# Second FFN product of a MetaFormer layer as three fp32r products of split halves, with loads of X five steps later

### What is the reference?

```python
x = x + conv_ref(ln_c(x), w1, b1, w2, b2)         # norm over channels, gates from a pooled mean, max of two affine maps
t = to_tokens(x)
v = ln_t(t)                                       # norm of each token
weights = v @ wr + br                             # router
_, idx = top_k(weights, 2048); sel = v[idx[:2047]]
h = gelu_tanh(sel @ w1 + b1)                      # 256 -> 1024
y = (h @ w2 + b2) * weights[idx]                  # 1024 -> 256: the second product
t = t + (zeros.at[idx].set(y) + v)
```

### What was edited?

`w2` is split into `w2_hi` and `w2_lo` (fp32r) at the start, as `w1` already was. The output of gelu is split too: ScalarE computes gelu twice, once rounded to fp32r into `g_hi`, once in float32 back into the PSUM bank; VectorE then subtracts `g_hi` from the bank into `g_lo`. The second product becomes `g_hi*w2_hi + g_lo*w2_hi + g_hi*w2_lo`: per step 12 fp32r matmuls of 256 columns where there were 4 float32 ones. TensorE waits for VectorE's `s_glo` where it waited for ScalarE's `s_g`, for the bank and for the second product. In VectorE's order the subtraction stands in the middle of each step. The loads of X stand five steps later in SyncE's order.

```diff
-          CV=-50, N2=-48.5, CVd=2.5, LX=-62, N2M=-29.5, TK=-27, TKd=1.4, ZS=-27.5, ZSd=1.5, RANK=-15.8,
+          CV=-50, N2=-48.5, CVd=2.5, LX=-57, N2M=-29.5, TK=-27, TKd=1.4, ZS=-27.5, ZSd=1.5, RANK=-15.8,
...
-        w2 = sb("w2", [P, HB, C], F32)
-        g = [sb(f"g{r}", [P, CHUNK], F32) for r in range(G_RING)]
+        w2_hi = sb("w2_hi", [P, HB, C], F32R)
+        w2_lo = sb("w2_lo", [P, HB, C], F32R)
+        g_hi = [sb(f"g_hi{r}", [P, CHUNK], F32R) for r in range(G_RING)]
+        g_lo = [sb(f"g_lo{r}", [P, CHUNK], F32R) for r in range(G_RING)]
...
                 if s >= 2 or -1 in p.offsets:
-                    pe.wait_ge(s_g, STEPS * p.b + s - 1)
+                    pe.wait_ge(s_glo, STEPS * p.b + s - 1)
...
             def second_product(b, q, s):
                 h, f, r = s % HB, s // HB, g_place(q, s)
-                pe.wait_ge(s_g, STEPS * b + s + 1)
+                pe.wait_ge(s_glo, STEPS * b + s + 1)
...
-                    m = nc.tensor.matmul(y_ps[half][:, (i % 2) * C:(i % 2 + 1) * C], g[r][:, tokens(i, P)],
-                                         w2[:, h, :], start=False, stop=(h == HB - 1), skip_group_check=True)
+                    for n, (g, w) in enumerate(((g_hi, w2_hi), (g_lo, w2_hi), (g_hi, w2_lo))):
+                        m = nc.tensor.matmul(y_ps[half][:, (i % 2) * C:(i % 2 + 1) * C],
+                                             g[r][:, tokens(i, P)], w[:, h, :], start=False,
+                                             stop=(h == HB - 1 and n == 2), skip_group_check=True)
...
-                        nc.scalar.activation(g[g_place(p.q, s)][:], bank[:], ACT.Gelu_apprx_tanh,
+                        nc.scalar.activation(g_hi[g_place(p.q, s)][:], bank[:], ACT.Gelu_apprx_tanh,
+                                             bias=fb1[:, h:h + 1])
+                        nc.scalar.activation(bank[:], bank[:], ACT.Gelu_apprx_tanh,
                                              bias=fb1[:, h:h + 1]).then_inc(s_g, 1)
...
+                nc.vector.tensor_copy(w2_hi[:], w2_raw)
...
+                nc.vector.tensor_tensor(w2_lo[:], w2_raw, w2_hi[:].bitcast(F32), ALU.subtract)
...
                 for s in range(STEPS):
                     for job in p.jobs("DVE", 2 * s):
                         stage(p, job)
+                    if ffn:
+                        dve.wait_ge(s_g, STEPS * p.b + s + 1)
+                        r = g_place(p.q, s)
+                        nc.vector.tensor_tensor(g_lo[r][:], h_ps[s % 2][:], g_hi[r][:].bitcast(F32),
+                                                ALU.subtract).then_inc(s_glo, 1)
                     if s % HB == 1 and (0 if s > HB else -1) in p.offsets:
```

More of the change, by code:

```diff
@@ L256, in metaformer_kernel @@
         s_g = sem("s_g")
+        s_glo = sem("s_glo")
         s_mm2 = sem("s_mm2")
@@ L336, in metaformer_kernel @@
         w1_raw = stage_area[:, 0:HALVES * H].rearrange("p (h m) -> p h m", h=HALVES)
+        w2_raw = stage_area[:, HALVES * H:HALVES * H + HB * C].rearrange("p (h c) -> p h c", h=HB)
         ones_sq = stage_area[:, 6 * H:6 * H + P]
@@ L355, in _ @@
             sp.dma_start(w1_raw, ffn_w1.rearrange("(h p) m -> p h m", p=P)).then_inc(s_wload, DMA)
-            sp.dma_start(w2[:], ffn_w2.rearrange("(h p) m -> p h m", p=P)).then_inc(s_wload, DMA)
+            sp.dma_start(w2_raw, ffn_w2.rearrange("(h p) m -> p h m", p=P)).then_inc(s_wload, DMA)
             sp.wait_ge(s_zero, 2)
@@ L920, in period @@
             def period(p):
+                ffn = 0 in p.offsets
                 if p.full:
```

### What does the profiler show before the change?

How to read it: one execution, slowest core, us unless ns; L and a number is a source line. 1 busy time by engine, 2 the same in 40 slices (tenths; PEclk the granted TensorE clock), 3 DMA queues, 4 the chain that set the end, 5 groups by cost and what they waited for, 6 DMA issues and landing times.

```text
span 4767.6 us, 83820 instructions
## 1 busy us (share of the span) xinstructions
PE 4401.7 (92%) x27204; PEld 3665.8 (77%) x27204; DVE 2967.9 (62%) x8881; ACT 2286.7 (48%) x4162; POOL 1526.2 (32%) x1541
## 2 busy tenths in 40 slices
PE   3499999999999999999999999999999999999989
PEld 2378777778777778777777878778777778878877
DVE  4766666666666666666666666666666666666531
ACT  2355554445554445554455554445544445555422
POOL 0232233332233332233332243332233332233331
PEclk8699999999999999999999999999999999999999
DMA  4443343443343443343443343443343443343221
GB/s 134 138 131 128 119 147 121 142 145 128 116 147 123 145 144 129 119 148 123 141 145 129 119 146 128 136 145 127 118 146 125 142 145 129 119 147 129 95 89 36
DMA packets 436395, 615.36 MB, mean 129 GB/s; under 512 B 42704, under 2 KB 314770, under 8 KB 435884
## 3 DMA queue, kind: packets, MB, share of 16 engines
q1 hardware_dynamic: 362156, 473.69, 31.3%
q0 software_dynamic: 73728, 135.56, 7.8%
HBM read 339.41 MB, written 337.64 MB: 142 GB/s over the span
## 4 chain that ended last, share of the span: by engine, by line
PE 80%; DMA 8%; DVE 4%; issue 3%; ACT 3%; SPq 1%; POOL 1%; DVEq 0%; ACTq 0%; POOLq 0%
PE psum L590 32%; PE psum L575 28%; PE psum L454 12%; DMA rows<-x_table 4%; DMA T<-x_tokens 4%; PE psum L539 3%; PE psum L489 2%; PE psum L588 1%; ACT un L653 1%; POOL x_table L421 1%; DVE branch L819 1%; DVE X L825 1%; DVE stats L769 1%; PE psum L476 1%; PE psum L500 1%
## 5 line engine op out<-in xcount | busy, mean ns | idle before, releaser
L590 PE MATMUL psum<-w,g 128*128 128x256 f32 x8192 | 1975.2, 381 | 0.0
L590 PEld LDWEIGHTS psum<-w,g 128*128 128x128 f32 x8192 | 1530.2, 190 | 242.2 <-issue 17.9
L667 ACT ACTIVATE g<-psum,fb 128x512 f32<-128x512 f32 x1024 | 702.7, 686 | 1632.4 <-PE psum L575 1632.0
L433 POOL DMA_INDIRECT out<-y_out,row_id x512 | 500.7, 978 | 2683.5 <-DVE y_out L915 2556.9
L421 POOL DMA_INDIRECT x_table<-T,index x1024 | 1024.3, 1000 | 554.5 <-issue 554.5
L575 PE MATMUL psum<-xs_hi,w_hi 128*128 128x512 f32 x2048 | 965.1, 471 | 7.4 <-issue 7.4
L575 PE MATMUL psum<-xs_hi,w_lo 128*128 128x512 f32 x2048 | 822.7, 402 | 0.0
L575 PE MATMUL psum<-xs_lo,w_hi 128*128 128x512 f32 x2048 | 821.5, 401 | 0.0
L819 DVE SCALAR_TENSOR_TENSOR branch<-psum,coef,branch 128x512 f32<-128x512 f32 x512 | 362.7, 749 | 736.3 <-ACT branch L646 735.9
L629 ACT ACTIVATE T<-T,offset,rstd 128x256 f32<-128x256 f32 x1024 | 528.4, 592 | 0.0
L769 DVE BATCH_NORM_STATS2 stats<-T 128x6 f32<-128x256 f32 x1024 | 358.2, 412 | 211.6 <-DMA T<-x_tokens 211.0
(11 more groups left out here) (117 smaller groups left out, 3445.7 us busy)
## 6 DMA issues: line engine op xcount, KB each, us to landing
T<-x_tokens SPq DMA_DIRECT2D x256, 512.0 KB, 6.0
X<-x SPq DMA_DIRECT2D x256, 512.0 KB, 4.4
out<-T SPq DMA_DIRECT2D x256, 512.0 KB, 3.6
rows<-x_table SPq DMA_DIRECT2D x128, 520.0 KB, 3.8
x_table<-T,index POOLq DMA_INDIRECT x1024
out<-y_out,row_id POOLq DMA_INDIRECT x512, 3.6
T<-ffn_w SPq DMA_DIRECT2D x1, 1024.0 KB, 5.4
w<-ffn_w SPq DMA_DIRECT2D x1, 1024.0 KB, 7.8
```

The lines of the kernel that those rows point to most:

```text
L433: pool.indirect_dma_start(out, IndirectOffsetOnAxis(ap=row_id[r][:, i:i + 1], axis=0), y_out[r][:, i, :], None, bounds_check=ROWS - 1, oob ...
L590: m = nc.tensor.matmul(y_ps[half][:, (i % 2) * C:(i % 2 + 1) * C], g[r][:, tokens(i, P)], w2[:, h, :], start=False, stop=(h == HB - 1), sk ...
L667: nc.scalar.activation(g[g_place(p.q, s)][:], bank[:], ACT.Gelu_apprx_tanh, bias=fb1[:, h:h + 1]).then_inc(s_g, 1)
```

### What were the times without the change?

| | |
|---|---|
| time, median of 3 runs | 4773.16 us (4766.62 to 4779.44) |
| profiled execution: its own time, its span | 4769.39 us, 4767.6 us |
| TensorE matmul busy | 4401.7 us (92%), 27204 instructions |
| VectorE busy | 2967.9 us (62%) |
| ScalarE busy | 2286.7 us (48%) |
| share of PE in the chain that ended last | 80% (second product L590 32%, first product L575 28%) |
| DMA in that chain | 8% (chosen rows 4%, token tiles 4%) |
| granted TensorE clock, mean | 0.966 |
| TensorE idle before the flips of X (L454) | 125.1 us, of it 95.0 us until VectorE's X (L825) |

### What happened to the run time?

New time over old: 1.0325, so slower.

| | before | changed |
|---|---|---|
| time, median | 4776.3 us (4766.6 to 4781.0, 4 runs) | 4926.9 us (4915.6 to 4950.7, 4 runs) |
| ratio | | 1.0325, 95% interval 1.0283 to 1.0367 |
| span of the profiled execution | 4767.6 us | 4913.8 us |
| TensorE matmul busy | 4401.7 us, 92% | 4250.5 us, 87% |
| VectorE busy | 2967.9 us, 62% | 3601.6 us, 73% |

What follows compares the result with a forecast made beforehand. The prediction took TensorE to bound the kernel, 92% busy with 80% of the chain of waits. It summed 4773 - 235 (product) - 95 (late X) + 140 (added work) = 4583 us, range 4400 to 4790.

Steps and rivals of the forecast that it cites:

- the charge for the added work: Gelu and subtraction ahead of branch and X work: 0.5 us per chunk of X plus VectorE's waits, together about 140 us.
- room in sum: ScalarE and VectorE, each step: can take 700 us more each, VectorE rising to about 78%.
- hide the latency: Second product, each step: comes two steps after gelu, which mostly hides the delay from VectorE's waits; no separate size.
- The forecast's own case for a slower kernel: Subtraction waits in VectorE's order; TensorE stalls 0.5 us each step, 510 us, rest gives back 330: 4950 us; slower 0.20.
- The split product: Second FFN product, each step: 1.73 us becomes 1.50, saving 0.23, over 1024 steps 235 us of TensorE's time.
- The late loads of X: SyncE's queue, once per image: X issued five steps later no longer holds it; 3 us an image, about 95 us gained.

### Why was the prediction wrong?

It forecast 4583 us (4400 to 4790), faster with 76%. The change made the kernel slower, 4927 us against 4776.

**The main cause.** The split of g (the output of gelu, cut into a high and a low half), a second gelu on ScalarE and a subtraction on VectorE in each of 1024 steps, costs 342 us: with both left out and the twelve fp32r matmuls and the late loads kept, the kernel took 4584.6 us. It costs this because the period of an image is not set by TensorE's total. It has two parts: the time to the index, at which VectorE writes where the chosen tokens are scattered to (in step 18 of the 32, counted from the start of step 0), and some 69 us behind it. Over seven traces:

| kernel | time us | index us | period us | period less index |
|---|---|---|---|---|
| changed, without the split of g | 4585 | 68.6 | 137.7 | 69.1 |
| changed, second gelu only (one run) | 4638 | 70.5 | 139.3 | 68.8 |
| before, X loaded late | 4711 | 72.9 | 141.2 | 68.3 |
| before | 4773 | 73.0 | 142.9 | 69.9 |
| changed, subtraction only (one run) | 4780 | 75.5 | 143.8 | 68.3 |
| changed | 4927 | 79.1 | 148.4 | 69.3 |
| changed, X loaded early | 5062 | 82.2 | 153.6 | 71.4 |

The time rises with the index, and what follows it stays within 68.3 to 71.4 us. The late loads alone leave the index where it was and take 1.6 us out of what follows. What fills that part is not the same in all seven. In the five kernels with late loads TensorE waits for the chosen rows in every image, 141 to 267 us in all. In the two with early loads it hardly does (25 and 33 us), GpSimd has 1 to 2% of the chain, and stalls behind SyncE's order lengthen steps 21 to 25 instead. With the split the index comes 10.5 us later (68.6 to 79.1), and the period grows by 10.7 us, which over 32 images is 342 us.

**The step that failed: the charge for the added work, 140 us.** It measured 342 us, 202 of the 344 us by which the forecast was off; the other 142 are gains that came out smaller (108 for the product, 34 for the late loads). The argument was that ScalarE and VectorE have room in sum (VectorE 62% busy before, forecast at 78%, which is 80% over the forecast's own 4583 us, and measured at 73%) and that two steps between gelu and product hide the latency. The second half is right: TensorE almost never waited for the subtraction itself, as its users in the changed kernel show (line of the subtraction, who waited for it: us, times):

```profile
who waited for it (us, times):
  PEld psum L579: 17.6, 9
  PEld psum L592: 0.9, 1
  PEld psum L595: 0.4, 1
  PE psum L579: 0.3, 1
```

What waited was the rest of VectorE's list, and TensorE behind it. In steps 0 to 17 TensorE sat idle 0.0 us an image in the kernel before and in the changed kernel without the split, and 6.7 us with the split (mean of 24 images): 3.9 us until VectorE's top-k counts, 1.3 us until its sums for the gates, 1.6 us until its branch and X work. The forecast named the last of these alone. The granted clock in these steps was 0.981 with the split and 0.998 without it, by an estimate from these figures another 1.3 us. Together that is 8.0 of the 9.2 us by which steps 0 to 17 are longer (75.3 against 66.1); the rest was not traced.

VectorE's busy share does not tell where this happens. Windows of one period of the changed kernel (us, busy and instructions of PE, PEld, DVE, ACT, POOL, granted clock, DMA share, GB/s), about steps 2 to 17, steps 18 to 28, the stall of step 29 and what follows:

```profile
2165.00:2235.00 70.00, 63.23 (x471) 54.13 (x470) 57.53 (x178) 45.86 (x86) 7.79 (x8) 0.98 0.49 159
2235.00:2285.00 50.00, 48.12 (x378) 42.84 (x377) 39.46 (x90) 28.64 (x50) 36.52 (x37) 1.00 0.44 138
2285.00:2295.00 10.00, 2.61 (x13) 2.01 (x12) 2.86 (x8) 4.36 (x8) 3.77 (x4) 0.65 0.36 114
2295.00:2306.00 11.00, 9.07 (x60) 7.63 (x60) 4.50 (x17) 4.17 (x8) 0.00 (x0) 0.81 0.02 5
```

In the first stretch VectorE is busy 57.5 of 70 us, 82%, with the top-k rounds and the scaling of tokens in it; in the second 79%, where TensorE idles 2.3 us an image. With the subtraction alone VectorE is busy 86% of steps 0 to 17, more than in the changed kernel (83%), and the kernel took 4780 us. What the traces show is a wait in the order of work. VectorE's counts go to TensorE in TensorE's own order, so the FFN's next product stands behind them. The chain of the changed kernel there (L804 scales tokens, L865 and L870 are a top-k round), and the timeline of the same moment:

```profile
2174.77 1.37 DVE T L804 x4
2176.14 0.64 DVE above L865
...
2176.80 0.67 DVE count L870
...
2177.51 0.18 PE psum L552
2177.69 1.89 PE psum L579 x6
```

```profile
2174.16 0.69 DVE L946 TENSOR_TENSOR g_lo<-psum,g_hi 128x512 fp32r<-128x512 f32 x1
...
2177.51 0.18 PE L552 MATMUL psum<-count,ones_b 128*128 128x15 bf16 x1 [2.33 <-DVE count L870]
```

The subtraction of 0.69 us starts at 2174.16, the scaling and the top-k round run behind it in order, and TensorE idles 2.33 us before the count. Over the kernel this wait is 139 us with the split of g and 20 us without it. The subtraction alone costs 195 us, the second gelu alone 53 us, and both together 94 us more than that sum. That the split's work on these two engines is the cause is shown by leaving it out. That its place in their order matters more than its amount is read from the waits; a kernel with the subtraction at another place was not run.

The forecast's own case for a slower kernel, 4950 us, lies close to the 4927 measured, and that is luck. It had TensorE stall 0.5 us in each step until the subtraction, 510 us, and the other terms give back 330. VectorE's order was the right place to look, but the subtraction itself was hardly waited for, the split cost 342 us, and the gains were 188 us.

**The split product, 235 us: too small by its own time, too large by its worth.** The twelve fp32r matmuls of a step were forecast at 1.50 us. They take 1.43 us, 0.119 each; against the 1.73 us of the float32 ones that is 0.30 us a step, 307 us over 1024 steps. But from the kernel with late loads alone (4711.2 us) to the one that also has the twelve matmuls and no split of g (4584.6 us) only 127 us are gained. In steps 0 to 17, where TensorE idles in neither of these two kernels, the 0.3 us a step bring the index forward from 72.9 to 68.6 us; what is gained behind the index is waited away. The forecast added every step's saving to the sum because TensorE held 80% of the chain of waits; that share did not say that a second path lay close beside it. The late loads alone bring that path to light: in the chain of that kernel PE has 53% and GpSimd 18%, where the kernel before has 80% and 1%. The Trainium skill ("TensorE: Matmul & The Clock Gate", "Back-to-back issue gap") gives columns / 2.4 + 2.5 ns for the gap of an isolated matmul at the full clock, 109 ns for 256 columns as an estimate from that page; the trace has 119 ns for a pair of load and matmul. For a stream of such pairs the section gives about 131 ns at 512 columns; here six of them take 1.40 us, 233 ns each, and the measured number decides. The section "Step-by-step: what each phase is for" says that the next weights load while a matmul runs, and the records of this case agree: loads of 190 ns each start 119 ns apart.

**The late loads of X, 95 us.** Alone they gain 61 us, ratio 0.9870 (0.9853 to 0.9888). Reading them as the end of a stall behind SyncE was right: the steps up to 29 lose 7.7 us an image, where the forecast counted 3. But the index stays at 73 us, so 5.1 us come back in step 29 as a wait for the chosen rows. In the changed kernel they are worth 135 us (5062 us with early loads): there the early loads also leave TensorE at a lower granted clock, 0.936 against 0.981 over steps 0 to 17, and the index comes 3.1 us later. So they are no part of the slowdown.

**The path behind the index.** It was not in the forecast. In the changed kernel it begins with GpSimd's queue: 5.0 us until the first scatter, behind scattered stores of FFN results, then 32 scatters of token rows at 1.28 us each with the gap before it (44 us from the first to the last, 43 in the kernel before). The last scatter lands 2.3 us later and the chosen rows load in 3.9 us. The remaining 14 us are the end of step 29 and steps 30 and 31, in which these rows are made ready for the next image's first step. That this queue, and not TensorE, sets the part behind the index was shown by moving the four stores of one chunk behind the scatters: the first scatter started 1.2 us behind the index, the path fell from 69.3 to 63.9 us and the kernel from 4927 to 4779 us, with the index hardly moved (79.1 to 79.7).

**The sum with measured terms:** 4773, late loads -61, twelve fp32r matmuls -127, split of g +342, makes 4927 us. It closes by construction, as each term is the difference of two kernels that follow one another; in another order the terms differ, as the 61 and 135 us of the late loads show.

### What carries over to other kernels?

In a software pipeline that carries one image's data-dependent step (here the top-k) through in-order engines, look for the period's two parts: the time to that step and the fixed path behind it; a saving counts only in the part that it shortens. Judge added work on a helper engine by what stands behind it in that engine's order and feeds the critical step, not by the engine's room in sum: at 73% busy over the span VectorE still made TensorE idle 6.7 us an image where it had idled 0.0. An instruction that nothing waits for directly can still slow the kernel through what stands behind it in its engine's order.

### What did the runs show of the hardware?

A stall costs more than its idle time, through TensorE's clock. Windows of 2 us around the stall of step 29 in the changed kernel (the third number from the end is the granted clock):

```profile
2285.00:2287.00 2.00, 0.38 (x4) 0.17 (x2) 1.32 (x5) 0.00 (x0) 1.70 (x2) 1.00 0.30 98
2287.00:2289.00 2.00, 0.00 (x0) 0.00 (x0) 0.00 (x0) 0.00 (x0) 1.39 (x3) 0.74 0.94 270
2289.00:2291.00 2.00, 0.00 (x0) 0.00 (x0) 0.00 (x0) 0.98 (x2) 0.68 (x1) 0.50 0.51 195
...
2295.00:2297.00 2.00, 2.00 (x14) 1.85 (x17) 1.03 (x3) 0.85 (x2) 0.00 (x0) 0.50 0.00 0
2297.00:2299.00 2.00, 2.00 (x20) 1.46 (x17) 1.01 (x3) 0.59 (x2) 0.00 (x0) 0.70 0.00 0
2299.00:2301.00 2.00, 2.00 (x16) 1.86 (x15) 0.02 (x1) 1.24 (x2) 0.00 (x0) 1.00 0.04 8
```

TensorE had no matmul for 6.84 us, the clock fell to 0.50 (1.2 GHz) meanwhile, and it was back at 1.00 (2.4 GHz) only in the window from 2299 us, 7 us after the next flip (a 128 by 128 transpose on TensorE) began at 2292.2. In between eight flips took 1.97 us in the chain where eight take 0.87 at full clock:

```profile
2294.73 1.97 PE psum L458 x8
...
2301.10 0.87 PE psum L458 x8
```

The Trainium skill ("TensorE: Matmul & The Clock Gate", "What's actually happening") names the same two levels, 1.2 and 2.4 GHz, and says that idling throttles the array; the trace agrees. The stall of step 29 stood in every image of the changed kernel, and the mean granted clock fell from 0.966 to 0.939. A shorter one did it too: behind the 2.33 us in which TensorE waited for the count, the granted clock fell to 0.50 in the window from 2179 to 2181 us, and the twelve matmuls of the second product took 2.56 us where they take 1.43. What the lower clock costs by itself was not measured apart.

The cost of fp32r against float32 also stands out: a 256-column float32 matmul took 0.43 us (two instructions), an fp32r one of the same size 0.119 us, so three fp32r matmuls (0.36 us) take less of TensorE than one float32 matmul; the work of splitting the operand comes on top.
